# One PSUM bank moved from the blockwise inverse to the projections of a gated delta-rule layer

## The chip, the cores and the metric

The kernel runs on all 8 cores of one Trainium2 chip. Every core computes one half (512 rows) of one of the four sequences, and no data passes between the cores. The metric is the device time in microseconds of the slowest core.

## What is computed

One layer: gated delta-rule attention with a short convolution, a residual and a layer norm, then a mixture of 8 experts (2 per token), again with a residual and a layer norm. What matters here is the attention:

```python
mixed = silu(conv4(x @ W_qkv))            # 16 key heads, 32 value heads, 128 wide, 4 taps
q, k = l2norm(q) * DK ** (-0.5), l2norm(k)
def step(S, (qt, kt, vt, gt, bt)):        # along the sequence
    S = S * exp(gt)
    S = S + kt * ((vt - kt @ S) * bt)
    return S, qt @ S
gated = core * silu(x @ W_z)
out = (rmsnorm(gated) * norm_w) @ W_out
```

The kernel does the recurrence in chunks of 128 rows. A chunk needs the inverse of a 128x128 triangular matrix, made of the decayed products of the keys.

## The kernel before

**Groups and heads.** A group g is one key head (16 of them) and one half of the rows: g even is the half before the core's own rows ("pre", for the state only), g odd the core's own half. So there are 32 groups, each with 4 chunks and, by the two value heads of a key head, 8 units of 128x128.

**Order by hand.** Each of TensorE, ScalarE, VectorE and GpSimd runs one list of parts (`ORDER`, lines 74 to 109) once per round (`run_pipeline`, line 155). A round advances by one head, that is two groups; a part `A_p2/1:1` is the projection 2 of the odd group of the round before. Engines wait for each other with semaphores alone, so a part that is late holds up all that stands behind it on its engine.

**The parts that the change touches.** `A_p0` to `A_p3` (line 714, six matmuls each) project 512 rows on the key, the query and two value heads. ScalarE does the newest tap of the convolution out of the bank (line 951), VectorE the other three (line 1147, three instructions for a pre group, six for an own one); the last of them frees the bank. `A_t0` to `A_t3` (line 737) transpose the result to tokens; the squares (line 978), the norms (line 1171) or the values (line 1001) read it. `A_b0`, `A_b1` (line 750) transpose back (copied at line 994), and `A_z` (line 726) is the gate. All of these share the rotating banks `bank_a`. `bank_table` (line 168) deals the banks out in TensorE's order: a use gets bank n mod the number of banks, and waits for the reader of the use that had the same bank before (`wait_a_bank`, line 688, and `a_reader`, line 620). There are 320 such uses.

**The inverse.** It is built up over six levels. `B_t2` (line 789) transposes the pairs that GpSimd made (line 1366). At level l, `B_q` (line 804, eight matmuls of 64 columns) writes q into `bank_b[0]`; VectorE (line 1209) masks it into x_l, at levels 4 and 5 ScalarE does (line 1064), and either signals `x_ready`. `B_x` then writes the lower columns of the inverse (line 816) into `bank_b[2]` and, except at level 5, the upper columns (line 824) into `bank_b[1]`. ScalarE copies the upper columns out first (line 1044, signals `inv_ready`), then the lower ones (line 1049, `inv_t_ready`). The next `B_q` waits for `inv_ready`, the next `B_x` for `x_ready` and `inv_t_ready`. At level 0 the upper columns also wait for `inv_ready` of level 4 of the group before (line 822).

**Ahead of an inverse.** `D_0` and `D_1` (lines 763 and 765) sum the decays, `B_kk` (line 774) multiplies the keys; VectorE scales the product (line 1182), GpSimd sets the diagonal (line 1358) and makes the pairs (line 1366), and then comes `B_t2`.

**Banks.** Of eight PSUM banks the projections have two (0, 1), the inverse three (2 to 4), decays and key products one (5) and the recurrence two (6, 7).

Of the kernel before, what the change touches and what calls it, by code (L numbers as in the profile page):

```python
# [25 lines left out]
P = 128  # L26
# [12 lines left out]
UNITS = CH * REP  # L39
# [10 lines left out]
LEVELS = 6  # L50
# [8 lines left out]
def parts(order):  # L59
# [51 lines left out]
A_BANK_USES = [f"A_{n}" for n in "p0 p1 p2 p3 t0 t1 t2 t3 b0 b1 z".split()]  # L111
C_BANK_USES = [f"{c}_{n}{h}" for c in "LF" for n in "ks w0 bw cw sw".split() for h in range(2)] + [
    "O_qm0", "O_qm1", "O_gt", "O_out"]
# [13 lines left out]


FRONT_BANK_USES = ["D_0", "D_1", "B_kk", "B_qk", "B_t2"]
BANK_GROUPS = [(A_BANK_USES, 2), (FRONT_BANK_USES, 1), (C_BANK_USES, 2)]  # L130
BEFORE_FIRST = -30000.0


# [34 lines left out]
def bank_table(uses, banks):  # L168

    table, order = {}, []  # L170
    for r in range(ROUNDS):
        for name, which, lag in ORDER["tensor"]:
            if name in uses:
                on = subject(name, 2 * (r - lag) + which)
                if on is not None and not (name in ("L_ks0", "L_ks1") and on.c == 0):
                    before = order[-banks] if len(order) >= banks else None
                    table[use_key(name, on)] = (len(order) % banks, before)
                    order.append((name, on))
    return table


def even_blocks(ap, s):

    if len(ap.shape) == 2:
        return ap.rearrange("p (k e s) -> p k e s", e=2, s=s)[:, :, 0, :]
    return ap.rearrange("p u (k e s) -> p u k e s", e=2, s=s)[:, :, :, 0, :]


def odd_blocks(ap, s):

    if len(ap.shape) == 2:
        return ap.rearrange("p (k e s) -> p k e s", e=2, s=s)[:, :, 1, :]
    return ap.rearrange("p u (k e s) -> p u k e s", e=2, s=s)[:, :, :, 1, :]
# [22 lines left out]
def in_turn(sem, count):  # L216
    return [Turn(sem, count, i) for i in range(count)]


def wait(engine, sem, value):  # L220

    if value <= 0:
        return
    if isinstance(sem, Turn):
        sem, value = sem.sem, (value - 1) * sem.count + sem.index + 1
    engine.wait_ge(sem, value)
# [252 lines left out]
def build_attention(nc, x_s, w_raw, w_s, conv_w, acc, tab_g, tab_b, tab_c, norm_s, consts, first, d, psum):  # L479


    with ExitStack() as ctx:
        def sb(name, shape, dt):
            return ctx.enter_context(nc.sbuf_tensor("at_" + name, shape, dt))
# [3 lines left out]
        def sem(name):  # L488
            sems.append(nc.alloc_semaphore(name="at_" + name))
            return sems[-1]  # L490
# [25 lines left out]
        inv = sb("inv", [P, 2, UNITS, P], F16)  # L516
        inv_h = sb("inv_h", [P, 2, UNITS, P], F16)
        inv_t = sb("inv_t", [P, SLOTS, UNITS, P], F32R)
        x_l = [sb(f"x_l{l}", [P, UNITS, P], F16) for l in range(LEVELS)]
# [9 lines left out]
        o_rms = sb("o_rms", [P, HALF], F32)  # L529
        o_T = sb("o_T", [P, HALF, P], F32)  # L530

        bank_a, bank_b, front, bank_c = psum[0:2], psum[2:5], psum[5], psum[6:8]
        a_table, c_table = bank_table(A_BANK_USES, len(bank_a)), bank_table(C_BANK_USES, len(bank_c))
        front_table = bank_table(FRONT_BANK_USES, 1)

# [34 lines left out]
        inv_ready = in_turn(sem("inv_ready"), LEVELS - 1)  # L570
# [35 lines left out]
        def reused(head):  # L606

            return CH * (head - 1)
# [75 lines left out]
        def _(pe):  # L684
            mm = nc.tensor.matmul
# [123 lines left out]
            def level_x(l):  # L809
                s = 2 << l  # L810

                def emit(g):
                    wait(pe, x_ready[l], g + 1)
                    wait(pe, *((inv_t_ready[l - 1], g + 1) if l else (inv_t_ready[LEVELS - 1], g)))
                    for u in range(UNITS):
                        last = mm(bank_b[2][:, u * P // 2:(u + 1) * P // 2], x_l[l][:, u, :],  # L816
                                  odd_blocks(inv_h[:, g % 2, u, :], s), start=True, stop=True)
                    last.then_inc(inv_t_done[l].sem, 1)
                    if l == LEVELS - 1:
                        return  # L820
                    if l == 0:
                        wait(pe, inv_ready[LEVELS - 2], g)
                    for u in range(UNITS):
                        last = mm(bank_b[1][:, u * P // 2:(u + 1) * P // 2], inv_h[:, g % 2, u, :],  # L824
                                  even_blocks(x_l[l][:, u, :], s), start=True, stop=True)
                    last.then_inc(inv_done[l].sem, 1)
                return emit
# [95 lines left out]
        def _(act):  # L923
            copy = nc.scalar.activation
# [112 lines left out]
            def store_level(l):  # L1037
                s = 2 << l
                shaped = "p (u k s) -> p u k s"

                def emit(g):
                    wait(act, (inv_done + [inv_t_done[-1]])[l], g + 1)
                    if l < LEVELS - 1:
                        copy(even_blocks(inv[:, g % 2], s), bank_b[1][:].rearrange(shaped, u=UNITS, s=s),  # L1044
                             ACT.Copy).then_inc(inv_ready[l].sem, 1)
                    if l == LEVELS - 1:
                        wait(act, cw_done[g % KINDS], reused(g // KINDS))
                    new = inv_h[:, g % 2] if l < LEVELS - 1 else inv_t[:, g % SLOTS]
                    copy(odd_blocks(new, s), bank_b[2][:].rearrange(shaped, u=UNITS, s=s),  # L1049
                         ACT.Copy).then_inc(inv_t_ready[l].sem, 1)  # L1050
                return emit

# [700 lines left out]
def build(nc, d):  # L1753
    with ExitStack() as ctx:
# [23 lines left out]
        with ExitStack() as rows:  # L1778
            def sb_rows(name, shape, dt):
                return rows.enter_context(nc.sbuf_tensor(name, shape, dt))  # L1780

            x_s = sb_rows("x_s", [P, 2, KT, SEQ], F32R)

            tab_g = sb_rows("tab_g", [P, HK, NCHUNK // 2, 2, 2, REP], F32)
            tab_b = sb_rows("tab_b", [P, HK, NCHUNK, REP], F32)
            tab_c = sb_rows("tab_c", [P, 2, HK, NCHUNK, REP], F32)
            norm_s = sb_rows("norm_s", [P, 1], F32)

            w_raw = sb_rows("w_raw", [P, KT, 6 * P], F32)
            w_s = sb_rows("w_s", [P, 2, KT, 6 * P], F32R)  # L1790
            conv_w = sb_rows("conv_w", [P, HK, PROJ * TAPS], F32)
            build_prepare(nc, x_s, w_raw, w_s, conv_w, acc, tab_g, tab_b, tab_c, norm_s, consts, consts_made, d, psum)
            build_attention(nc, x_s, w_raw, w_s, conv_w, acc, tab_g, tab_b, tab_c, norm_s, consts, first, d, psum)
# [45 lines left out]
```

## Time and profile before

| what | value |
|---|---|
| median of 3 runs | 1195.07 us (1194.11 to 1195.8) |
| the profiled execution, its own time | 1196.72 us |
| its slowest core, core 1, first to last instruction | 1195.0 us |
| spans of the eight cores | 1186.6 us (core 5) to 1195.0 us (core 1) |
| mean granted TensorE clock of core 1, of core 5 | 0.965, 0.975 |
| busy on core 1: TensorE, VectorE, ScalarE, GpSimd | 1094.8, 879.5, 879.9, 627.1 us |

The first 36 us prepare the rows and the decays, the attention runs to about 1040 us and the experts to the end. Between 182 and 926 us the rounds repeat and each takes 57.2 us. The granted clock is given as a share of 2.4 GHz: 1.00 is that level and 0.50 is 1.2 GHz. "[1.86 <-DVE at_conv L1147]" behind an instruction says that its engine was idle for 1.86 us before it and what released it. The end of a matmul is modelled; its start is not.

### The profile page before, as it was taken

The numbers are of one execution on the slowest core, as the hardware profiler recorded it, in microseconds if no ns is written. First come the engines' busy times: TensorE is split into PE (matmuls) and PEld (weight loads), VectorE is DVE, ScalarE is ACT, GpSimd is POOL, SyncE is SP. The second block draws the span as 40 slices with busy tenths as digits, with TensorE's granted clock in tenths as the row PEclk, the third lists the DMA queues.
The fourth block names the chain that finished last, engine by engine and source line by source line (L and its number), as shares of the span: only waits on it lengthen the run. The fifth ranks groups of instructions, "written<-read, shape, count | busy, mean of one in ns | idle before, by whom it ended". The sixth has DMA issues, their size and how long they took to land. (4 is left out here: it accounts for less than half of the span.)

```text
span 1195.0 us, 29406 instructions; the slowest of 8 cores (1186.6 to 1195.0 us)
## 1 busy us (share of the span) xinstructions
PE 1094.8 (92%) x10292; PEld 952.3 (80%) x10292; DVE 879.5 (74%) x1943; ACT 879.9 (74%) x2370; POOL 627.1 (52%) x700
## 2 busy tenths in 40 slices
PE   3678899999999999999999999999999987589998
PEld 3457688888888888888888888888888766378887
DVE  3648798888888898989898889898988742244444
ACT  3368788889898989898989898888888842244441
POOL 3134546565656555555555555555565512279672
PEclk9779999999999999999999999999999996789999
DMA  2100000000000000000000000000000020114300
GB/s 69 45 9 10 17 5 19 24 15 24 23 16 23 15 23 21 19 19 19 19 19 20 20 19 19 21 17 29 19 2 19 5 68 1 54 62 150 106 1 19
DMA packets 38559, 33.06 MB, mean 28 GB/s; under 512 B 5264, under 2 KB 34192, under 8 KB 38416
## 3 DMA queue, kind: packets, MB, share of 16 engines
q1 hardware_dynamic: 37440, 31.08, 8.8%
q8 instruction: 87, 1.43, 0.5%
q14 instruction: 56, 0.46, 0.1%
q10 hardware_dynamic: 976, 0.10, 0.1%
HBM read 30.65 MB, written 0.52 MB: 26 GB/s over the span
## 5 line engine op out<-in xcount | busy, mean ns | idle before, releaser
L1147 DVE SCALAR_TENSOR_TENSOR at_conv<-bank,conv_w,at_conv 128x511 f32<-128x511 f32 x336 | 249.8, 743 | 16.8 <-ACT at_conv L951 8.5
L714 PE MATMUL bank<-x_s,w_s 128*128 128x512 f32 (+1 forms) x768 | 201.8, 397 | 4.0 <-DVE at_conv L1147 2.2
L714 PEld LDWEIGHTS bank<-x_s,w_s 128*128 128x128 f32 x768 | 134.3, 195 | 27.2 <-DVE at_conv L1147 3.3
L1209 DVE TENSOR_TENSOR at_x_l<-bank,level_mask 128x512 f16<-128x512 f32 x128 | 88.0, 687 | 56.3 <-PE bank L804 55.3
L1382 POOL TENSOR_TENSOR at_k_dec<-at_k_tok,at_last_decay 128x256 f32<-128x256 f32 x112 | 68.6, 613 | 96.3 <-PE bank L850 96.3
L850 PE MATMUL bank<-at_resid_r,at_inv_t 128*128 128x128 f32 x512 | 106.1, 289 | 10.0 <-DVE at_o_tok L1277 3.9
L1044 ACT ACTIVATE at_inv<-bank 128x512 f16<-128x512 f32 x160 | 96.2, 601 | 14.0 <-PE bank L824 10.5
L804 PEld LDWEIGHTS bank<-at_inv,at_b_h 128*128 128x128 f16 x1536 | 62.0, 99 | 47.3 <-ACT at_inv L1044 23.6
L850 PEld LDWEIGHTS bank<-at_resid_r,at_inv_t 128*128 128x128 f32 x512 | 81.5, 192 | 21.2 <-issue 10.1
L951 ACT ACTIVATE at_conv<-bank,conv_w 128x512 f32<-128x512 f32 x112 | 78.8, 704 | 24.8 <-PE bank L714 21.6
L1049 ACT ACTIVATE at_inv_h<-bank 128x512 f16<-128x512 f32 x160 | 96.8, 605 | 0.0
L1358 POOL TENSOR_SCALAR_AFFINE_SELECT at_b_t<-at_b_t 128x1024 f32<-128x1024 f32 x32 | 35.9, 1121 | 115.1 <-DVE at_b_t L1182 115.1
L1513 PE MATMUL bank<-moe_xT,moe_w_s 128*128 128x512 f32 x384 | 92.5, 401 | 3.6 <-DVE moe_h_f L1629 2.1
L1343 POOL TENSOR_SCALAR_AFFINE_SELECT at_spread<-tab_g 128x1024 fp32r<-128x1024 f32 x64 | 70.1, 1095 | 37.9 <-PE bank L765 32.5
L1513 PEld LDWEIGHTS bank<-moe_xT,moe_w_s 128*128 128x128 f32 x384 | 73.7, 194 | 20.1 <-issue 3.0
L804 PE MATMUL bank<-at_inv,at_b_h 128*128 128x64 f16 x1536 | 78.9, 195 | 10.4 <-ACT at_inv L1044 5.7
L1366 POOL TENSOR_TENSOR at_inv_h<-at_b_t,pair_mask 128x1024 f16<-128x1024 f32 x32 | 86.9, 2716 | 2.7
L850 PE MATMUL bank<-at_w_val,at_b_t 128*128 128x128 f32 x512 | 84.6, 293 | 3.7 <-ACT at_w_val L1079 2.5
L1158 DVE SCALAR_TENSOR_TENSOR at_silu<-at_silu,at_conv 128x512 f32<-128x512 f32 x112 | 84.1, 773 | 1.1 <-ACT at_silu L964 1.1
L816 PE MATMUL bank<-at_inv_h,at_x_l 128*128 128x64 f16 x1536 | 78.4, 195 | 5.3 <-DVE at_x_l L1209 5.0
L1071 ACT ACTIVATE at_resid_r<-at_resid 128x256 fp32r<-128x256 f32 x128 | 54.2, 423 | 38.5 <-DVE at_resid L1228 38.5
L839 PE MATMUL bank<-at_state,at_kT 128*128 128x256 f32 x224 | 75.2, 418 | 5.8 <-DVE at_state L1265 3.3
(189 smaller groups left out, 3012.3 us busy)
## 6 DMA issues: line engine op xcount, KB each, us to landing
w_raw<-in_w_proj SPq DMA_DIRECT2D x60, 128.0 KB, 2.6
moe_w_raw<-in_w SPq DMA_DIRECT2D x14, 512.0 KB, 4.6
at_w_o<-in_w_out SPq DMA_DIRECT2D x16, 256.0 KB, 2.8
w_raw<-in_w_proj SPq DMA_DIRECT2D x15, 256.0 KB, 3.1
moe_wo_raw<-in_wo SPq DMA_DIRECT2D x7, 512.0 KB, 6.3
w_raw_first<-in_w SPq DMA_DIRECT2D x2, 512.0 KB, 6.1
w_raw<-in_w_proj SPq DMA_DIRECT2D x1, 768.0 KB, 6.1
pre_x_pre<-in_x SPq DMA_DIRECT2D x1, 512.0 KB, 6.1
```

What stands on the lines that cost most here:

```text
L714: last = mm(a_bank(name, g)[:, 0:cols.stop - cols.start], w_s[:, a, kt, w_cols(j)], x_s[:, b, kt, cols], start=(n == 0), stop=(n == KT * 3 ...
L804: last = mm(bank_b[0][:, u * P // 2:(u + 1) * P // 2], b_h[:, g % 2, u, :], even_blocks(inv[:, g % 2, u, :], s), start=True, stop=True)
L816: last = mm(bank_b[2][:, u * P // 2:(u + 1) * P // 2], x_l[l][:, u, :], odd_blocks(inv_h[:, g % 2, u, :], s), start=True, stop=True)
L850: last = mm(c_bank(name, on)[:, h * P:(h + 1) * P], lhs_of(on, h), rhs[:, on.kind, h, :], start=True, stop=True)
L951: last = copy(conv[:, j % 2], bank[:], ACT.Copy, scale=conv_w[:, g // KINDS, tap:tap + 1])
L1044: copy(even_blocks(inv[:, g % 2], s), bank_b[1][:].rearrange(shaped, u=UNITS, s=s), ACT.Copy).then_inc(inv_ready[l].sem, 1)
L1049: copy(odd_blocks(new, s), bank_b[2][:].rearrange(shaped, u=UNITS, s=s), ACT.Copy).then_inc(inv_t_ready[l].sem, 1)
L1147: tap = nc.vector.scalar_tensor_tensor(rows, ahead, weight, rows, ALU.mult, ALU.add)
L1158: nc.vector.scalar_tensor_tensor(silu[:, j % 2], silu[:, j % 2], 1.0, conv[:, j % 2], ALU.add, ALU.mult).then_inc(silu_done[j], 1)
L1209: nc.vector.tensor_tensor(even_blocks(x_l[l][:], s), bank_b[0][:].rearrange("p (u k s) -> p u k s", u=UNITS, s=s), mask.to_broadcast([P, U ...
L1366: nc.gpsimd.tensor_tensor(inv_h[:, g % 2], b_t[:, g % SLOTS], consts["pair_mask"][:].unsqueeze(1).to_broadcast([P, UNITS, P]), ALU.mult).t ...
L1513: last = mm(psum[2 * (m % 2) + w][:], w_s[:, e % W_SLOTS, a, w, kt, m * P:(m + 1) * P], xT[:, x, kt, :], start=(n == 0), stop=(n == 3 * KT ...
```

## The change

The inverse now has two banks: q and the upper columns share `bank_b[0]`, and the lower columns have `bank_b[1]`. The wait at level 0 for the group before is taken out. The projections rotate over three banks (0 to 2). The order of the parts on every engine stays as it is; `BANK_GROUPS` (line 130) is not read by the code that is run.

```diff
--- before.py
+++ after.py
@@ -127,7 +127,7 @@
 
 
 FRONT_BANK_USES = ["D_0", "D_1", "B_kk", "B_qk", "B_t2"]
-BANK_GROUPS = [(A_BANK_USES, 2), (FRONT_BANK_USES, 1), (C_BANK_USES, 2)]
+BANK_GROUPS = [(A_BANK_USES, 3), (FRONT_BANK_USES, 1), (C_BANK_USES, 2)]
 BEFORE_FIRST = -30000.0
 
 
@@ -529,7 +529,7 @@
         o_rms = sb("o_rms", [P, HALF], F32)
         o_T = sb("o_T", [P, HALF, P], F32)
 
-        bank_a, bank_b, front, bank_c = psum[0:2], psum[2:5], psum[5], psum[6:8]
+        bank_a, bank_b, front, bank_c = psum[0:3], psum[3:5], psum[5], psum[6:8]
         a_table, c_table = bank_table(A_BANK_USES, len(bank_a)), bank_table(C_BANK_USES, len(bank_c))
         front_table = bank_table(FRONT_BANK_USES, 1)
 
@@ -813,15 +813,13 @@
                     wait(pe, x_ready[l], g + 1)
                     wait(pe, *((inv_t_ready[l - 1], g + 1) if l else (inv_t_ready[LEVELS - 1], g)))
                     for u in range(UNITS):
-                        last = mm(bank_b[2][:, u * P // 2:(u + 1) * P // 2], x_l[l][:, u, :],
+                        last = mm(bank_b[1][:, u * P // 2:(u + 1) * P // 2], x_l[l][:, u, :],
                                   odd_blocks(inv_h[:, g % 2, u, :], s), start=True, stop=True)
                     last.then_inc(inv_t_done[l].sem, 1)
                     if l == LEVELS - 1:
                         return
-                    if l == 0:
-                        wait(pe, inv_ready[LEVELS - 2], g)
                     for u in range(UNITS):
-                        last = mm(bank_b[1][:, u * P // 2:(u + 1) * P // 2], inv_h[:, g % 2, u, :],
+                        last = mm(bank_b[0][:, u * P // 2:(u + 1) * P // 2], inv_h[:, g % 2, u, :],
                                   even_blocks(x_l[l][:, u, :], s), start=True, stop=True)
                     last.then_inc(inv_done[l].sem, 1)
                 return emit
@@ -1041,12 +1039,12 @@
                 def emit(g):
                     wait(act, (inv_done + [inv_t_done[-1]])[l], g + 1)
                     if l < LEVELS - 1:
-                        copy(even_blocks(inv[:, g % 2], s), bank_b[1][:].rearrange(shaped, u=UNITS, s=s),
+                        copy(even_blocks(inv[:, g % 2], s), bank_b[0][:].rearrange(shaped, u=UNITS, s=s),
                              ACT.Copy).then_inc(inv_ready[l].sem, 1)
                     if l == LEVELS - 1:
                         wait(act, cw_done[g % KINDS], reused(g // KINDS))
                     new = inv_h[:, g % 2] if l < LEVELS - 1 else inv_t[:, g % SLOTS]
-                    copy(odd_blocks(new, s), bank_b[2][:].rearrange(shaped, u=UNITS, s=s),
+                    copy(odd_blocks(new, s), bank_b[1][:].rearrange(shaped, u=UNITS, s=s),
                          ACT.Copy).then_inc(inv_t_ready[l].sem, 1)
                 return emit
```

## Rows read from the trace of the kernel before

**Rows 1.** Busy us by stretch, core 1: us, PE, PEld, DVE, ACT, POOL, PEclk, DMA, GB/s.

```profile
500.00:550.00 50.00, 49.08 (x513) 43.64 (x511) 41.90 (x98) 43.91 (x117) 26.28 (x31) 1.00 0.07 19
```

**Rows 2.** Waits of TensorE between 182 and 926 us: total, times, longest.

```profile
PE bank L804 <- ACT at_inv L1044: 3.9, 13, 0.3
```

**Rows 3.** Order of time, TensorE, 45 to 72 us (start, us, what, [idle before]).

```profile
45.60 1.41 PE L765 MATMUL bank<-at_spread,at_after_r 128*128 128x512 f32 x2
...
47.82 2.93 PE L714 MATMUL bank<-x_s,w_s 128*128 128x512 f32 x6 [0.80 <-DVE at_conv L1147]
...
51.47 1.41 PE L765 MATMUL bank<-at_spread,at_after_r 128*128 128x512 f32 x2
...
53.94 2.93 PE L714 MATMUL bank<-x_s,w_s 128*128 128x512 f32 x6 [1.06 <-DVE at_conv L1147]
...
60.22 0.63 PE L737 MATMUL bank<-ident,at_silu 128*128 128x128 f32 x4 [1.86 <-DVE at_conv L1147]
...
65.26 0.62 PE L789 MATMUL bank<-ident_h,at_inv_h 128*128 128x128 f16 x8 [3.02 <-POOL at_inv_h L1366]
...
70.10 1.41 PE L765 MATMUL bank<-at_spread,at_after_r 128*128 128x512 f32 x2
...
71.32 0.65 PE L804 MATMUL bank<-at_inv,at_b_h 128*128 128x64 f16 x8
```

**Rows 4.** Order of time, VectorE and GpSimd, the same stretch.

```profile
57.62 0.75 DVE L1147 SCALAR_TENSOR_TENSOR at_conv<-bank,conv_w,at_conv 128x511 f32<-128x511 f32 x1 [2.32 <-ACT at_conv L951]
...
59.99 1.22 DVE L1182 TENSOR_TENSOR at_b_t<-bank,at_decay 128x1024 f32<-128x1024 f32 x1
...
61.28 1.48 POOL L1358 TENSOR_SCALAR_AFFINE_SELECT at_b_t<-at_b_t 128x1024 f32<-128x1024 f32 x1 [6.64 <-DVE at_b_t L1182]
```

**Rows 5.** Order of time, 103 to 121 us, three engines.

```profile
103.49 0.41 PE L804 MATMUL bank<-at_inv,at_b_h 128*128 128x64 f16 x8 [0.30 <-ACT at_inv L1044]
...
104.23 1.64 PE L714 MATMUL bank<-x_s,w_s 128*128 128x512 f32 x6 [0.34 <-DVE at_conv L1147]
...
105.90 0.69 ACT L951 ACTIVATE at_conv<-bank,conv_w 128x512 f32<-128x512 f32 x1 [0.95 <-PE bank L714]
...
109.33 0.63 PE L737 MATMUL bank<-ident,at_silu 128*128 128x128 f32 x4 [0.64 <-DVE at_conv L1147]
...
112.11 0.75 DVE L1147 SCALAR_TENSOR_TENSOR at_conv<-bank,conv_w,at_conv 128x511 f32<-128x511 f32 x1 [0.62 <-ACT at_conv L951]
...
120.09 0.62 PE L789 MATMUL bank<-ident_h,at_inv_h 128*128 128x128 f16 x8 [1.65 <-POOL at_inv_h L1366]
```

**Rows 6.** Busy us of the stretch 106 to 112, core 1.

```profile
106.00:112.00 6.00, 5.36 (x65) 4.20 (x64) 5.08 (x10) 5.72 (x15) 1.90 (x3) 1.00 0.01 4
```

**Rows 7.** Order of time, TensorE, about 130 us.

```profile
129.63 0.41 PE L816 MATMUL bank<-at_inv_h,at_x_l 128*128 128x64 f16 x8 [0.79 <-DVE at_x_l L1209]
...
129.87 0.40 PE L824 MATMUL bank<-at_x_l,at_inv_h 128*128 128x64 f16 x8
...
130.31 1.64 PE L714 MATMUL bank<-x_s,w_s 128*128 128x512 f32 x6
```

**Rows 8.** Order of time in the full pipeline, about 555 us.

```profile
553.87 2.31 DVE L1147 SCALAR_TENSOR_TENSOR at_conv<-bank,conv_w,at_conv 128x511 f32<-128x511 f32 x3
...
556.01 0.41 PE L804 MATMUL bank<-at_inv,at_b_h 128*128 128x64 f16 x8 [0.30 <-ACT at_inv L1044]
...
556.32 1.64 PE L714 MATMUL bank<-x_s,w_s 128*128 128x512 f32 x6
```

**Rows 9.** Groups between 200 and 960 us: weight loads of the projections (busy us, mean ns, idle us).

```profile
L714 PEld LDWEIGHTS bank<-x_s,w_s 128*128 128x128 f32 x612 | 103.8, 189 | 15.9
```

**Rows 10.** Busy us of the stretch 67 to 84, core 1.

```profile
67.00:84.00 17.00, 13.78 (x125) 10.78 (x126) 7.12 (x14) 9.48 (x33) 5.50 (x8) 0.51 0.06 16
```

**Rows 11.** Busy us of the stretch 67 to 84, core 5.

```profile
67.00:84.00 17.00, 13.18 (x164) 10.19 (x162) 8.86 (x19) 13.18 (x42) 5.38 (x8) 0.93 0.06 16
```

**Rows 12.** Order of time, core 5, pair transposes of the third group.

```profile
114.55 0.62 PE L789 MATMUL bank<-ident_h,at_inv_h 128*128 128x128 f16 x8 [1.63 <-POOL at_inv_h L1366]
```

## The prediction

> **What bounds the kernel now.** I read four views in this order: the busy time of stretches, the waits of TensorE, the order of time around each projection, and the granted clock of two cores. In the middle of the attention TensorE is the engine that is nearly always busy: 49.08 of 50 us, against 41.90 for VectorE and 43.91 for ScalarE [rows 1]. The list of waits then shows what the few gaps are: products of the inverse waiting for ScalarE's copy of the upper columns (3.9 us in 13 waits over 744 us) [rows 2]. It is the longest entry of that list, and no projection (line 714) and no transpose into a projection bank (line 737) stands in it. So a third projection bank has almost nothing to take away there. It has something to take away only where the pipeline fills, in the first 130 us, where projections and transposes sit idle behind the convolution, which is the reader of their bank [rows 3].
>
> **The inverse's side: q and the upper columns in one bank.** This adds no wait. Line 824 writes the shared bank after line 816's eight products, which already waited for x_ready, and x_ready is signalled by the reader of q. The next q (line 804) already waits for inv_ready, which the copy out of the shared bank signals. Level 5 writes no upper columns, and the next group's q_0 already waits for x_ready[5]. The lower columns keep a bank to themselves and are copied second, as before. A price could only come in through a wait that is now new, and there is none, so I take 0. The least and the most it could be: 0, because the orderings are the same ones. The wait taken out of level 0 (32 of them) stood in front of line 824, which has no entry in the list of waits [rows 2]: also 0.
>
> **The projections' side.** The 320 uses of these banks now wait for the reader three uses back, not two. I cost each stall by the starts of TensorE's instructions: the start seen, less the start that the instruction ahead allows.
>
> *Filling, first group.* A pair of decay products (line 765) lets the next group start 1.22 us after it at this clock (70.10 to 71.32) [rows 3]. Before the projection at 47.82 they start at 45.60, so it could start at 46.82: 1.00 us. The convolution is the reader that it waited for. Then the order on TensorE is transposes, second decay products, projection of the next group, which starts at 53.94 while the decay products ahead of it start at 51.47 and allow 52.69: 1.25 us more. With three banks it waits for the normalised keys, which are older. The transposes at 60.22 idle 1.86 us for the convolution that starts at 57.62. That wait goes too, but nothing late hangs on it: what ends last is another chain. The projection of 53.94 is awaited by ScalarE's first tap, that by VectorE (2.32 us idle at 57.62), behind whose taps the key matrix stands at once (59.99), awaited by GpSimd at 61.28 and by TensorE's pair transposes at 65.26 (3.02 us idle) [rows 3, 4]. Every link of it was idle before the link ahead, so it moves as a whole by 1.00 + 1.25 = 2.25 us, and what the transposes gain at 60.22 ends in the idle time before 65.26.
>
> *Filling, second round.* Eight f16 products allow the next group 0.24 us after their first (129.63 to 129.87) [rows 7]. The projection at 104.23 follows eight that start at 103.49: 104.23 - 103.73 = 0.50 us. ScalarE waits for that projection (0.95 us idle at 105.90) [rows 5] and is then busy for 5.72 of 6.00 us [rows 6]; VectorE waits for it at 112.11, ahead of the key matrix that leads to the idle 1.65 us at 120.09 [rows 5]. So the 0.50 us are on the path. A second bank wait before the transposes of this round (0.64 us of idle time at 109.33) [rows 5] is beside ScalarE's full stretch; I give it 0, at most 0.64. The projection at 130.31 follows eight products from 129.87: 0.20 us, and the chain q, mask, x stands behind it [rows 7].
>
> *Full pipeline.* One projection per round is late: it starts at 556.32, when the taps that read the second bank back end at 553.87 + 2.31 = 556.18; the eight q products ahead (556.01) would allow 556.25 [rows 8]. That is 0.07 us, in 14 rounds 1.0 us. What follows it on ScalarE and VectorE was waiting for TensorE, so I let it through whole; it is worth 0 to 1.0.
>
> **The sum.** 2.25 + 0.50 + 0.20 + 1.0 = 3.95 us, say 4.0. The execution profiled took 1196.72 us (its slowest core spans 1195.0, with 1.7 around it) and would come to 1192.7. It stands 1.65 us above the median of the three runs, 1195.07, so the median should be 1191.1. The bounds: if every gain of the filling is taken back and the round keeps its length, 0; if the waits off the path count as well (1.86 and 0.64) 6.5.
>
> **The rivals.**
>
> 1. *The gain is given back.* The orders are written out, so whatever runs ahead must stop where a later engine is late. ScalarE at 5.72 of 6.00 us [rows 6] is such a place: if the 2.25 us are eaten there, or by the waits for copies, the sum is 0.5 to 2.3 and the time 1192.8 to 1194.6. Against it: the idle time before each link named above. Chance 0.22.
>
> 2. *Hidden bank waits in the full pipeline.* Between 200 and 960 us the weight loads of line 714 show 15.9 us of idle time in front of them [rows 9], though its matmuls have no entry among the waits. If that idle time were bank waits that modelled matmul ends cover, up to 15.9 us more would go: 1175.2. Against it: by the starts, which nothing models, only the one late projection is held up. Chance 0.03. The Trainium skill ("Perfetto Trace Analysis", "Identifying the Most-Contended Engine") says that matmul busy time is a poor measure of headroom and weight-load busy time a good one. By that rule the full pipeline has 6.4 of its 50 us free (43.64 busy) and not 0.9 [rows 1], which speaks for this rival.
>
> 3. *The clock comes up sooner.* Between 67 and 84 us core 1 was granted 0.51 (the lower level, 1.2 GHz, nearly all the time), core 5 0.93; core 5 reaches the pair transposes of the third group at 114.55, core 1 at 120.09, 5.5 us apart in the same program [rows 5, 10, 11, 12]. If the projections, now closer together, bring the slowest core to where core 5 stands, it gains up to 5.5 us besides the 4.0: 1185.6. Chance 0.08. The Trainium skill ("TensorE: Matmul & The Clock Gate", "A second HAM failure mode: psum-queue depth-cycling") tells of a kernel in which TensorE paused briefly between groups as it cycled through PSUM banks, and its clock kept dropping. Here the full pipeline is granted 1.00 with two banks [rows 1], so that holds, if anywhere, in the filling.
>
> 4. *Slower: the low clock lasts into the second round.* Nothing else in the change can cost. The price by rows: over the 17 us from 67 to 84 the clocks of the two cores differ by 0.42, and the cores end up 5.5 us apart [rows 10, 11, 12]; that is at most 5.5 / (17 x 0.42) = 0.77 us for each us at the low level. If the earlier chain, with no more work beside it than before, keeps the slowest core low for 10 us beyond 84, it loses 7.7 us against the 4.0 gained: 1198.8. It becomes a loss from 5.2 us of added low clock on. Chance 0.09.
>
> **How the numbers follow.** Forecast 0.58, rivals 0.22, 0.03, 0.08 and 0.09. A measurement of this kernel tells 0.2% (2.4 us) from no change: below 1192.7 is faster, above 1197.5 slower. Of the forecast's chance 0.05 lies above 1192.7 (should the full pipeline's 1.0 and part of the rest fail), and all of rival 1 is within the bound. Faster: 0.53 + 0.03 + 0.08 = 0.64; same: 0.05 + 0.22 = 0.27; slower 0.09. The forecast alone spans 1189 to 1193. The range goes up to 1195.5 for rival 1 and down to 1187.0 for half of rival 3, which leaves out rival 4, rival 2 and the rest of rival 3, some 0.17.
>
> **What would show it.** The profile after should have: the first pair transposes at about 63.0 on a core with core 1's clock (65.26 before), with its 3 us of idle time for GpSimd unchanged; no idle time before line 714 for VectorE's convolution after 40 us; rounds in the full pipeline of the same length, shorter by at most 0.1 us; q products that wait for ScalarE's copy as often and as long as now. The prediction is wrong if the pair transposes come as early as said and the end of the attention does not, or if the rounds change by over 0.2 us each (3 us in all), or if a wait of line 824 or 804 appears that was not there.

## The result, and the profile after

The kernel with three projection banks takes 1192.04 us (median of 19 runs) against 1195.46 us before (19 runs beside them). Leaving out the runs in which one die was slower at a lower granted clock, the ratio is 0.9974, 95% interval 0.9966 to 0.9981: 3.1 us faster, between 2.3 and 4.1. That is clear of no change.

The cores of the profiled execution, with span and mean granted clock:

```profile
core 0: 1180.5 us, clock 0.981
core 1: 1185.8 us, clock 0.974
core 2: 1188.9 us, clock 0.971
core 3: 1191.0 us, clock 0.965
core 4: 1185.9 us, clock 0.974
core 5: 1188.8 us, clock 0.971
core 6: 1185.8 us, clock 0.974
core 7: 1189.3 us, clock 0.968
```

The profiled execution took 1192.67 us (1196.72 before). The slowest core went from 1195.0 to 1191.0 us, the median of the eight spans from 1191.5 to 1187.3.

**Filling.** Order of time of four engines on core 3, 44 to 62 us (start, us, what, idle time before):

```profile
44.95 1.41 PE L765 MATMUL bank<-at_spread,at_after_r 128*128 128x512 f32 x2
...
46.16 2.76 PE L714 MATMUL bank<-x_s,w_s 128*128 128x512 f32 x6
...
49.64 0.81 PE L765 MATMUL bank<-at_spread,at_after_r 128*128 128x512 f32 x2
...
50.28 1.55 PE L714 MATMUL bank<-x_s,w_s 128*128 128x512 f32 x6
...
53.08 0.69 ACT L949 ACTIVATE at_conv<-bank,conv_w 128x512 f32<-128x512 f32 x1 [0.36 <-DVE at_silu L1156]
...
53.80 0.75 DVE L1145 SCALAR_TENSOR_TENSOR at_conv<-bank,conv_w,at_conv 128x511 f32<-128x511 f32 x1 [0.35 <-ACT at_conv L949]
...
54.10 0.60 PE L737 MATMUL bank<-ident,at_silu 128*128 128x128 f32 x4
...
56.16 1.22 DVE L1180 TENSOR_TENSOR at_b_t<-bank,at_decay 128x1024 f32<-128x1024 f32 x1
...
56.30 1.67 PE L714 MATMUL bank<-x_s,w_s 128*128 128x512 f32 x6 [1.60 <-DVE at_conv L1145]
...
57.45 1.48 POOL L1356 TENSOR_SCALAR_AFFINE_SELECT at_b_t<-at_b_t 128x1024 f32<-128x1024 f32 x1 [4.75 <-DVE at_b_t L1180]
...
61.43 1.03 PE L789 MATMUL bank<-ident_h,at_inv_h 128*128 128x128 f16 x8 [3.45 <-POOL at_inv_h L1364]
```

The first projection of this stretch starts 1.21 us after the decay products ahead of it, the next one 0.64 us after those ahead of it: neither waits for a convolution any more (against [rows 3]). The value transposes at 54.10 have no idle time either, but the projection behind them, at 56.30, now idles 1.60 us for the convolution: three uses back is the projection of 50.28. That wait is beside the path.

The chain behind the second projection has the links of [rows 4] in the same order (53.80, 56.16, 57.45, 61.43), and the pair transposes still idle 3.45 us for GpSimd. What has changed is what holds up ScalarE's first tap, ahead of them. On core 1 of the kernel before it waited for the projection:

```profile
56.91 0.69 ACT L951 ACTIVATE at_conv<-bank,conv_w 128x512 f32<-128x512 f32 x1 [2.33 <-PE bank L714]
```

Now, at 53.08, VectorE's step of line 1156 releases it, and VectorE itself idles 0.35 us at 53.80 where it idled 2.32. The pair transposes start at 61.43 on core 3, at 65.26 on core 1 before. Of these 3.8 us, 0.65 are the start of the attention on the two cores (the first projection at 35.21 and at 35.86).

The clock came up with it. The stretch 43 to 57 us before, on core 0, and after, on core 1 (each at its kernel's middle level; the columns are those of [rows 1]):

```profile
43.00:57.00 14.00, 9.85 (x38) 7.26 (x38) 8.68 (x14) 7.75 (x25) 3.99 (x5) 0.76 0.01 3
```

```profile
43.00:57.00 14.00, 10.58 (x48) 7.73 (x48) 11.04 (x18) 8.64 (x27) 4.96 (x6) 0.88 0.01 2
```

Six cores had 0.76 there before and two less (0.52, 0.64); after it six had 0.88, one 0.76 and core 0 1.00, so TensorE's lower level (1.2 GHz) took a smaller part of this stretch. The level also sets how soon a group may follow a pair of decay products: 1.22 us at the lower one (70.10 to 71.32) [rows 3], 0.64 at the upper one (49.64 to 50.28 above). Core 1, from which [rows 3] are, was the slowest of the kernel before there, at 0.52. On core 0 the clock was at the upper level by the second decay products already:

```profile
50.56 0.82 PE L765 MATMUL bank<-at_spread,at_after_r 128*128 128x512 f32 x2
53.03 1.66 PE L714 MATMUL bank<-x_s,w_s 128*128 128x512 f32 x6 [1.65 <-DVE at_conv L1147]
...
63.08 0.62 PE L789 MATMUL bank<-ident_h,at_inv_h 128*128 128x128 f16 x8 [3.02 <-POOL at_inv_h L1366]
```

**Second round and full pipeline.** The late projection of the second round, the transposes behind it and the third group's pair transposes (against [rows 5]):

```profile
99.43 1.65 PE L714 MATMUL bank<-x_s,w_s 128*128 128x512 f32 x6
...
103.72 0.60 PE L737 MATMUL bank<-ident,at_silu 128*128 128x128 f32 x4
...
115.05 0.62 PE L789 MATMUL bank<-ident_h,at_inv_h 128*128 128x128 f16 x8 [1.65 <-POOL at_inv_h L1364]
```

The projection and the transposes lost their idle time. The projection of [rows 7], a little later, also follows the products ahead of it sooner:

```profile
124.92 0.41 PE L816 MATMUL bank<-at_inv_h,at_x_l 128*128 128x64 f16 x8 [0.79 <-DVE at_x_l L1207]
...
125.40 1.64 PE L714 MATMUL bank<-x_s,w_s 128*128 128x512 f32 x6
```

It starts 0.48 us after the x products, where it was 0.68 (129.63 to 130.31). The clock of that round moved as well. From the third to the fourth pair transposes all eight cores had 0.93 before; after it one had 1.00, four 0.93, two 0.87 and core 6 0.76. Most of that stage on core 1 before, and on core 6 after (columns as in [rows 1]):

```profile
120.00:145.00 25.00, 21.13 (x228) 17.21 (x228) 17.21 (x38) 20.09 (x58) 11.12 (x15) 0.93 0.04 12
```

```profile
108.00:136.00 28.00, 22.74 (x224) 18.43 (x224) 16.48 (x39) 20.04 (x55) 11.55 (x14) 0.76 0.04 11
```

In the full pipeline the one late projection (against [rows 8]):

```profile
548.54 2.31 DVE L1145 SCALAR_TENSOR_TENSOR at_conv<-bank,conv_w,at_conv 128x511 f32<-128x511 f32 x3
...
550.69 0.41 PE L804 MATMUL bank<-at_inv,at_b_h 128*128 128x64 f16 x8 [0.30 <-ACT at_inv L1042]
...
550.93 1.41 PE L714 MATMUL bank<-x_s,w_s 128*128 128x512 f32 x5
```

It starts 0.24 us after the q products ahead of it, the least that [rows 7] allow, where it was 0.31; its old reader ends at 550.85. The waits between 182 and 926 us (total, times, longest) are the old ones, the inverse's as in [rows 2]:

```profile
PE bank L804 <- ACT at_inv L1042: 3.9, 13, 0.3
PE bank L848 <- DVE at_o_tok L1275: 3.6, 13, 0.3
```

And the weight loads of the projections, whose idle time one rival wanted to spend (busy us, mean ns, idle us; against [rows 9]):

```profile
L714 PEld LDWEIGHTS bank<-x_s,w_s 128*128 128x128 f32 x612 | 103.9, 189 | 16.0
```

15.9 became 16.0 us: the third bank took none of it away.

To compare kernels without the luck of one core I take four stages from the starts of TensorE's instructions on all eight cores: first projection to first pair transposes (filling 1), second to third pair transposes (filling 2), fifth to last pair transposes (full, 27 groups), and last pair transposes to the last product of the attention (drain). The way from the first to the second pair transposes and from the third to the fifth is in none of them, as its clock differs from core to core. Medians over the cores, in us:

| kernel | filling 1 | filling 2 | full | drain, least and most |
|---|---|---|---|---|
| before | 28.14 | 25.89 | 770.33 | 88.1, 92.2 |
| after | 25.45 | 25.16 | 769.59 | 88.2, 93.3 |
| E1, two banks shared by the inverse, the third unused | 28.14 | 25.88 | 770.27 | 88.1, 92.2 |
| E2, old waits in the filling | 28.26 | 25.88 | 769.57 | 89.3, 92.6 |
| E3, old waits after the filling | 25.43 | 25.16 | 770.35 | 88.3, 92.4 |
| E4, bank to the recurrence | 28.61 | 25.89 | 764.32 | 84.7, 90.3 |
| E5, old waits before two transposes | 25.34 | 25.39 | 769.69 | 88.1, 93.2 |
| E6, old waits before two projections | 28.27 | 25.17 | 769.60 | 88.1, 93.3 |
| E7, bank lent to the projections, then the recurrence's | 25.35 | 25.89 | 764.29 | 84.7, 90.3 |

### The profile page after: what moved, and what is told of

The parts are those of the page before. It is cut to its first block and busy times, and to the rows that moved or that the text cites. A ratio compares the mean times of both kernels' runs of the same rounds, so it can differ in the third digit from the quotient of the medians.

```text
span 1191.0 us, 29406 instructions; the slowest of 8 cores (1180.5 to 1191.0 us)
## 1 busy us (share of the span) xinstructions
PE 1093.0 (92%) x10292; PEld 951.4 (80%) x10292; DVE 879.6 (74%) x1943; ACT 880.7 (74%) x2370; POOL 627.4 (53%) x700
## 5 line engine op out<-in xcount | busy, mean ns | idle before, releaser
L1511 PE MATMUL bank<-moe_xT,moe_w_s 128*128 128x512 f32 x384 | 92.4, 400 | 3.6 <-DVE moe_h_f L1627 2.1
```

The costliest lines, as they stand in the source:

```text
L1511: last = mm(psum[2 * (m % 2) + w][:], w_s[:, e % W_SLOTS, a, w, kt, m * P:(m + 1) * P], xT[:, x, kt, :], start=(n == 0), stop=(n == 3 * KT ...
```

## The experiments

All are made from the changed kernel.

**E1. Is sharing a bank free?**

```diff
-        bank_a, bank_b, front, bank_c = psum[0:3], psum[3:5], psum[5], psum[6:8]
+        bank_a, bank_b, front, bank_c = psum[0:2], psum[3:5], psum[5], psum[6:8]
```

> The inverse has its two banks as in the change, the projections keep two banks, one bank lies unused. Theory (sharing a bank costs the inverse nothing): as before, 1195.5 us within 0.2%, ratio 1.000; first projection to first pair transposes 28.1 us and the 27 pair transposes from the fifth group's to the last group's 770.3 us, as before (medians of the cores, by starts). Rival (sharing costs, and the third bank brings more than 3 us and pays for it): ratio above 1.002, the 770.3 longer by 1 us or more.

Measured: 1196.19 us, ratio 1.0003 (0.9993 to 1.0013), every stage as before. The waits of its TensorE on core 0, 182 to 926 us:

```profile
PE bank L804 <- ACT at_inv L1042: 3.9, 13, 0.3
...
PE bank L848 <- DVE at_o_tok L1275: 3.5, 13, 0.3
```

So q and the upper columns in one bank cost nothing, and the wait taken out of level 0 brought nothing. All of the change's gain is the third bank's.

**E2. Old waits in the filling alone.** A third bank stays in the rotation; the wait of the two-bank table is put back beside the new one for chosen uses.

```diff
+        two_banks = bank_table(A_BANK_USES, 2)
+        def held(name, on):
+            g = on.g if isinstance(on, Chunk) else on
+            return name != "A_z" and g < 4
...
-                before = a_table[use_key(name, on)][1]
-                if before:
-                    wait(pe, *a_reader(*before))
+                tables = (a_table, two_banks) if held(name, on) else (a_table,)
+                for table in tables:
+                    before = table[use_key(name, on)][1]
+                    if before:
+                        wait(pe, *a_reader(*before))
```

> The change, with the old two-bank waits added back for the projections' uses of the first four groups. Theory (most of the gain is from filling): filling as before, 28.1 us to the first pair transposes (25.5 with the change) and 25.9 us from the second to the third (25.2 with the change); full pipeline as with the change, 769.6 us from the fifth to the last pair transposes. Time some 0.7 us below before, 1194.8, ratio 0.9994. Rival (the gain is in the full pipeline, hidden waits): ratio 0.9975 as the change.

Measured: 1196.77 us, ratio 1.0007 (0.9997 to 1.0016). The pair transposes of the first, fifth and last group on core 0:

```profile
63.86 1.03 PE L797 MATMUL bank<-ident_h,at_inv_h 128*128 128x128 f16 x8 [2.17 <-POOL at_inv_h L1372]
...
173.97 0.61 PE L797 MATMUL bank<-ident_h,at_inv_h 128*128 128x128 f16 x8
...
943.49 0.62 PE L797 MATMUL bank<-ident_h,at_inv_h 128*128 128x128 f16 x8 [0.16 <-POOL at_inv_h L1372]
```

From 173.97 to 943.49 are 769.52 us, the full pipeline of the change; the filling is the old one. The stages came out as the theory said. The total does not show the 0.7 us of the full pipeline (0.9994 was expected, and the interval begins at 0.9997); seven of its eight cores had a long drain (92.3 to 92.6 us), of which more below.

**E3. Old waits after the filling alone.** The same edit with

```diff
+            return name == "A_z" or g >= 4
```

> The change, with the old two-bank waits added back for every use from the fifth group on. Theory: filling as with the change (25.5 and 25.2 us), full pipeline as before, 770.3 us. Time 1192.7, ratio 0.998. Rival (the gain is in the full pipeline): ratio 1.000.

Measured: 1193.5 us, ratio 0.9979 (0.9969 to 0.9989). Fifth and last group on core 0:

```profile
169.20 0.61 PE L797 MATMUL bank<-ident_h,at_inv_h 128*128 128x128 f16 x8
...
939.39 0.62 PE L797 MATMUL bank<-ident_h,at_inv_h 128*128 128x128 f16 x8 [0.17 <-POOL at_inv_h L1372]
```

770.19 us: the old full pipeline, with the new filling. The gain is in the filling, all but 0.7 us of it.

**E5. Old waits before the value transposes alone.** The same edit with

```diff
+            return (name, g) in (("A_t3", 0), ("A_t3", 1))
```

> The change, with the old two-bank wait added back before the value transposes A_t3 of the first two groups alone. Theory (these waits were beside the path): nothing is lost, first projection to first pair transposes 25.4 us (24.6 to 26.2 by core, as with the change), second to third pair transposes 25.2. Rival (the waits of the transposes were on the path): 26 us or more, up to 27.3, and 25.8.

It ran twice (1191.41 and 1214.79 us), too seldom for a ratio, and is measured by its stages. First, second and third group on core 0:

```profile
59.87 0.62 PE L797 MATMUL bank<-ident_h,at_inv_h 128*128 128x128 f16 x8 [3.02 <-POOL at_inv_h L1372]
...
87.90 0.62 PE L797 MATMUL bank<-ident_h,at_inv_h 128*128 128x128 f16 x8
...
113.29 0.62 PE L797 MATMUL bank<-ident_h,at_inv_h 128*128 128x128 f16 x8 [1.64 <-POOL at_inv_h L1372]
```

The wait of the first group costs nothing (filling 1 is 25.34 us), as the prediction had it. That of the second does, against the expectation of 25.2: 113.29 - 87.90 = 25.39 us against 25.16 with the change, on all eight cores 25.39 to 25.45 against 25.13 to 25.21. So of the 0.73 us that filling 2 gained, 0.24 are these transposes'.

**E6. Old waits before two projections alone.**

```diff
+            return (name, g) in (("A_p3", 0), ("A_p0", 1))
```

> The change, with the old two-bank wait added back before A_p3 of group 0 and A_p0 of group 1 alone. Theory (these two carry the gain of the first group): first projection to first pair transposes back to 28.1 us, 28.1 to 29.4 by core; second to third still 25.2. Rival (the transposes or the clock carry part of it): 26 to 27.5.

Measured: 1196.05 us, ratio 0.9992 (0.9969 to 1.0015), an interval too wide to decide; the stages do: filling 1 is back to 28.27 us. The same groups on core 0, and the clock of core 1 between 43 and 57 us:

```profile
63.45 0.73 PE L797 MATMUL bank<-ident_h,at_inv_h 128*128 128x128 f16 x8 [3.47 <-POOL at_inv_h L1372]
...
89.15 0.62 PE L797 MATMUL bank<-ident_h,at_inv_h 128*128 128x128 f16 x8
...
114.27 0.62 PE L797 MATMUL bank<-ident_h,at_inv_h 128*128 128x128 f16 x8 [1.63 <-POOL at_inv_h L1372]
```

```profile
43.00:57.00 14.00, 10.21 (x42) 7.63 (x42) 8.38 (x13) 7.88 (x26) 4.01 (x5) 0.76 0.05 16
```

Two waits, put back, take the 2.8 us away again, and the granted clock goes back to 0.76 on seven of the eight cores. These two waits are the first group's gain. The experiment does not separate the idle time that they cost from the clock that falls with it.

**E4. The freed bank for the recurrence.** The waits left in the full pipeline are of two kinds, and one of them is for a bank: TensorE waits for the reader of the outputs (line 1275, 3.6 us in 13 waits above), because the recurrence rotates over two.

```diff
-        bank_a, bank_b, front, bank_c = psum[0:3], psum[3:5], psum[5], psum[6:8]
+        bank_a, bank_b, front, bank_c = psum[0:2], psum[3:5], psum[5], psum[6:8] + [psum[2]]
```

> The freed bank goes to the recurrence (three banks instead of two) and the projections keep two. Theory (banks pay where their wait ends last, and in the full pipeline that is the recurrence: TensorE idles 4.1 us in 14 waits for the outputs' reader, by starts some 0.45 us in each round at the first product of the own chunk): rounds shorter by 0.3 to 0.6 us, the 770.3 us down by 4 to 8; filling as before, 28.1 us. Time 1187 to 1191, ratio 0.993 to 0.997. Rival (another wait takes its place at once, as the orders are fixed): 770 us, ratio 1.000.

Measured: 1189.64 us, ratio 0.995 (0.9935 to 0.9964). The waits of TensorE on core 0, 182 to 926 us, and the fifth and last group there:

```profile
PE bank L804 <- ACT at_inv L1042: 4.0, 13, 0.3
```

```profile
170.72 0.61 PE L789 MATMUL bank<-ident_h,at_inv_h 128*128 128x128 f16 x8
...
935.02 0.62 PE L789 MATMUL bank<-ident_h,at_inv_h 128*128 128x128 f16 x8 [0.24 <-POOL at_inv_h L1364]
```

The outputs' wait is gone, and the full pipeline takes 764.30 us: 6.0 less, 0.22 for each group. The drain is shorter too, 84.7 us against 88.1 on the cores with the kindest clock, since the recurrence runs there as well; the expectation had forgotten it.

**E7. Both, one after the other.** The recurrence needs no bank before its first product, which comes after the projections' 16th use. So the bank serves the projections for 15 uses and then the recurrence; its first use there waits for the last reader on the other side.

```diff
+def loan_table(uses, banks, loaned_for, banks_then, first=None):
+    table, count = {}, 0
+    last = list(first or [None] * banks)
+    used = [i - banks for i in range(banks)]
...
+                    open_banks = range(banks if count < loaned_for else banks_then)
+                    i = min(open_banks, key=lambda b: used[b])
+                    table[use_key(name, on)] = (i, last[i])
+                    last[i], used[i] = (name, on), count
+                    count += 1
+    return table, last
...
-        bank_a, bank_b, front, bank_c = psum[0:3], psum[3:5], psum[5], psum[6:8]
-        a_table, c_table = bank_table(A_BANK_USES, len(bank_a)), bank_table(C_BANK_USES, len(bank_c))
+        bank_a, bank_b, front, bank_c = psum[0:3], psum[3:5], psum[5], psum[6:8] + [psum[2]]
+        a_table, a_last = loan_table(A_BANK_USES, 3, 15, 2)
+        c_table, _ = loan_table(C_BANK_USES, 3, 0, 3, first=(None, None, a_last[2]))
...
-                    wait(pe, *c_reader(*before))
+                    wait(pe, *(a_reader if before[0] in A_BANK_USES else c_reader)(*before))
```

> The freed bank serves the projections for their first 15 uses and the recurrence ever after, two banks for the projections from then on. Theory (the two gains are in different stages and add up): filling 25.4 us to the first pair transposes as with the change, second to third 25.9 as before, fifth to last 764.3 as with the bank given to the recurrence. Time 1186.5 to 1187.5, ratio 0.9925. Rival (the recurrence's gain and the filling's eat each other): ratio 0.995 as with the bank given to the recurrence.

Measured: 1184.2 us, ratio 0.9887 (0.9875 to 0.9898), 13.5 us faster than the kernel before by the ratio and the fastest of all here. Its first, fifth and last group on core 0:

```profile
61.31 1.01 PE L808 MATMUL bank<-ident_h,at_inv_h 128*128 128x128 f16 x8 [3.46 <-POOL at_inv_h L1383]
...
168.81 0.61 PE L808 MATMUL bank<-ident_h,at_inv_h 128*128 128x128 f16 x8
...
933.29 1.06 PE L808 MATMUL bank<-ident_h,at_inv_h 128*128 128x128 f16 x8
```

By stages the gains add up to 12.2 us: 2.8 in filling 1, 6.0 in the full pipeline, 3.4 in the shortest drain (the longest went from 92.2 to 90.3). The expectation left that drain out. The ratio's 13.5 (12.2 to 14.9 by its interval) is 1.3 us more. From the first projection to the fifth pair transposes the median went from 136.7 to 132.8 us, 3.9, so 1.1 of them can lie in the filling beside filling 1, where the clock differs from core to core; this was not tried by itself.

## Why the prediction came out as it did

The forecast was 1191.1 us, 4.0 below the median; measured is a ratio that makes it 3.1 below, and 1192.04 lies within the range. Step by step:

- *The shared bank costs nothing, the removed wait brings nothing.* Shown by E1 (1.0003, and no stage differs by 0.1 us).
- *First group, 2.25 us.* The place was right (E6), and so was the transposes' wait lying beside the path (E5). The size was low: filling 1 lost 2.7 us. Two errors in it pull opposite ways. The second stall was costed with the 1.22 us that decay products take at the lower level, on core 1. On core 0 (50.56 to 53.03 us, 2.47) it is 2.47 - 0.64 = 1.83 us and not 1.25, and with the higher clock the first projection could come earlier too. And the chain did not move as a whole: from the second projection to the pair transposes it took 10.05 us before (53.03 to 63.08, core 0) and takes 11.15 after (50.28 to 61.43, core 3), with the second projection itself at the upper level in both. The whole 1.1 us lies ahead of VectorE's taps (2.42 us from the projection to them became 3.52; from the taps on it is 7.63 in both), where ScalarE's first tap now waits for VectorE. That the errors cancelled in part is luck. What the clock's rival (the third) named did happen, in small: between 67 and 84 us the cores had 0.50 to 0.93, median 0.67, before and 0.71 to 1.00, median 0.81, after.
- *Second round, 0.50 us.* 0.73 measured. The term for the transposes at 109.33, taken as 0 with 0.64 as its bound, was 0.24 (E5). This step was wrong: ScalarE's full stretch did not cover that wait whole.
- *The projection at 130.31, 0.20 us.* 0.20 measured, where the clock lets it be seen: from the x products ahead of that projection to the fourth pair transposes it is 15.99 to 16.01 us on all eight cores before and 15.79 to 15.80 on the five cores after that had no second stretch at the lower level. The whole stage from the third to the fourth pair transposes does not show it (median 25.53 before, 25.66 after), because its clock changed: it takes 25.47 to 25.75 us by core before and 24.18 to 28.61 after.
- *Full pipeline, 1.0 us.* 0.74 over 27 groups (E2 and E3 agree). The mechanism held; not all of the 0.07 us a round came through.
- *The rest.* The terms of all the filling and the full pipeline add up to what was said: first projection to fifth pair transposes took 136.7 us before and 133.7 after, and the full pipeline 0.74 less, 3.7 in all against 3.95. But the parts of the filling measured above are 2.7 + 0.73 + 0.20 = 3.6 us, and 3.0 arrived at the fifth pair transposes; the stage from the third to the fourth, 0.13 us longer where 0.20 less was forecast, took half of the rest, and the other half is not placed. That the filling's total fits the forecast's 2.95 so well is luck too. Of the 3.7 the total shows 3.1 (2.3 to 4.1), and the drain is where the rows show something given back.

The drain of the attention has its own clock luck, which the prediction did not deal with. It takes 88.2 us on core 0 of the kernel after and 93.2 on core 3. The stretches of both, the same work:

```profile
934.00:1022.00 88.00, 65.94 (x461) 54.88 (x462) 34.72 (x91) 31.84 (x95) 25.69 (x32) 0.87 0.08 25
```

```profile
939.00:1033.00 94.00, 72.62 (x465) 59.78 (x464) 34.85 (x91) 31.86 (x95) 26.18 (x33) 0.78 0.08 23
```

The clock was 0.87 in the one and 0.78 in the other. Before, the long drains took 91.5 to 92.2 us, after 92.2 to 93.3, so some 1 us of the gain is given back on the cores with a long one. By the other runs this goes with the third bank from the fifth group on and not with the earlier filling: where the projections have it there (E2, E5, E6) the long drains take 91.9 to 93.3 us, and where they have not (E1, E3) 91.2 to 92.4, all but two of them under 91.6. The shortest are 88.1 to 88.3 in all of these but E2, which has only one below 92, of 89.3. Why the clock is lower there stays open.

The rivals:

- The first, the gain eaten by a later engine, happened in small: 1.1 us behind VectorE, in the first group and not at the place that it named.
- The second did not: the idle time of the weight loads was not bank waits (15.9 to 16.0 us). The Trainium skill ("Perfetto Trace Analysis", "Identifying the Most-Contended Engine") judges the headroom of TensorE by weight-load busy time and not by matmul busy time. No run here decides between the two: E4 took 6.0 of 770 us out of the full pipeline, and the matmuls leave 0.9 of 50 us free, the weight loads 6.4 [rows 1], so both leave room for it.
- The third, a clock that comes up sooner, held in part and only up to about 84 us, as said.
- The fourth, a low clock that lasts into the second round, did not happen in that stretch, but a little later it did on three cores: with 0.76 to 0.87 between the third and fourth pair transposes they took 27.3 to 28.6 us there, where the longest before was 25.75.
- The third and the fourth used the 5.5 us between core 1 and core 5 in [rows 5, 12]. Of these, 1.1 lie before the first projection (35.86 and 34.72 us), so a fifth of the price that they put on the clock was not the clock's.

Of the signs that the prediction asked for, one did not come: it wanted no idle time before line 714 for VectorE's convolution after 40 us, and the projection at 56.30 has 1.60 us.

## What to carry to other kernels

A bank is worth most where its wait ends last, and that differs by stage: the projections wanted it in the first 28 us of the attention, the recurrence in the full pipeline and the drain. Ask of every buffer in a fixed rotation who waits for its reader in each stage, and lend it while its owner is idle. Cost a wait by the starts of the instructions around it, not by the idle time shown, and do it on a core of each clock level. Before letting a chain move as a whole, look at how much idle time the other engines on it have left.

## What was not expected of the hardware

Taking two bank waits out of a stretch of 14 us raised the granted clock there from 0.76 to 0.88 on most cores, and the two waits put back lowered it again (E6). The same change moved the clock of a round some 70 us later, up on one core and down on three; E3, E5 and E6, which have the third bank there, show such cores too, and before, E1, E2 and E4 have 0.93 on all eight. And a modelled matmul end hides part of a wait: the projection at 53.94 shows 1.06 us idle [rows 3], while by starts it was 1.25 us late.
